# First token tiles as three products of float32r halves

## The diff under test

The patches of each first tile and the token weights are split into a high part, rounded to float32r, and the remainder. ScalarE rounds, GpSimd subtracts for the patches, and VectorE subtracts for the weights (once). TensorE multiplies the high patches with high and low weights side by side (384 columns) and the low patches with the high weights (192 columns), into two column ranges of one bank, which VectorE adds in two operations. The tiles of `tokens_b` and of `last_tokens` stay fp32. To make room, `aout_sb` shares memory with the first stage, and its five loads move from slots 29 to 31 and steps 3 and 4 to steps 3 and 4 alone. The patch buffers are released by the split and not by the product.

```diff
-        aout_sb = sb("aout_sb", [128, NATOM, KH, D], F32)
+        wsp = sb("wsp", [128, KP, 2 * D], F32R, actx)
+        xah = sb("xah", [128, 2, KP, 128], F32R, actx)
+        xal = sb("xal", [128, 2, KP, 128], F32R, actx)
+        aout_sb = sb("aout_sb", [128, NATOM, KH, D], F32, bctx)
...
 # DMA queue
-            mid_slot.update({29 + a: lambda a=a: load_aout(a) for a in range(3)})
...
-                    eng.wait_ge(toka_done, i + 5)
+                    eng.wait_ge(xal_ready, i + 5)
                     eng.dma_start(xa_sb[:, i % 4], xa[i + 8]).then_inc(ld_xa[i % 4], 16)
...
-            schedule(slot, step, {0: load_classes, 1: load_more, 2: load_rows_c, 3: lambda: load_aout(3),
-                                  4: lambda: load_aout(4), 12: class_out})
+            schedule(slot, step, {0: load_classes, 1: load_more, 2: load_rows_c, 3: lambda: load_aout(0, 3),
+                                  4: lambda: load_aout(3, NATOM), 12: class_out})
...
 # TensorE, tokens_a
-                eng.wait_ge(ld_xa[b], (n // 4 + 1) * 16)
+                if n == 0:
+                    eng.wait_ge(wsp_low, 3)
+                eng.wait_ge(xal_ready, n + 1)
                 if after(n, 2):
                     eng.wait_ge(ha_ready, n - 1)
-                patch_products(ps_a[n % 2], xa_sb[:, b]).then_inc(toka_done, 1)
+                b, out = n % 2, ps_a[n % 2]
+                for k in range(KP):
+                    if k == KP - 1:
+                        eng.matmul(out[:, D:2 * D], xal[:, b, k, :], wsp[:, k, 0:D], start=False, stop=False)
+                    mm = eng.matmul(out[:, 0:2 * D], xah[:, b, k, :], wsp[:, k, :], start=(k == 0), stop=(k == KP - 1))
+                    if k < KP - 1:
+                        eng.matmul(out[:, D:2 * D], xal[:, b, k, :], wsp[:, k, 0:D], start=False, stop=False)
+                mm.then_inc(toka_done, 1)
...
 # ScalarE
+            def high_wtok(k):
+                part = slice(2 * k, 2 * k + 2)
+                eng.wait_ge(ld_first[k], 32)
+                eng.copy(wsp[:, part, 0:D], wtok_sb[:, part, :]).then_inc(wsp_high, 1)
+
+            def high_patches(n):
+                if not valid(n, NB):
+                    return
+                eng.wait_ge(ld_xa[n % 4], (n // 4 + 1) * 16)
+                if after(n, 2):
+                    eng.wait_ge(toka_done, n - 1)
+                eng.copy(xah[:, n % 2], xa_sb[:, n % 4]).then_inc(xah_ready, 1)
...
                 if i == -4:
+                    for k in range(3):
+                        high_wtok(k)
+                    high_patches(0)
                     high_c(0)
+                high_patches(i + 5)
                 high_parts(i + 3)
...
 # GpSimd
+            def low_patches(n):
+                if not valid(n, NB):
+                    return
+                eng.wait_ge(xah_ready, n + 1)
+                eng.tensor_tensor(xal[:, n % 2], xa_sb[:, n % 4], xah[:, n % 2], ALU.subtract).then_inc(xal_ready, 1)
...
                 if i == -4:
+                    low_patches(0)
                     scale_c(0)
                 low_parts(i + 3)
+                low_patches(i + 5)
                 columns_c(i + 2)
...
 # VectorE
+            def low_wtok(k):
+                part = slice(2 * k, 2 * k + 2)
+                eng.wait_ge(wsp_high, k + 1)
+                eng.tensor_tensor(wsp[:, part, D:2 * D], wtok_sb[:, part, :], wsp[:, part, 0:D],
+                                  ALU.subtract).then_inc(wsp_low, 1)
...
                 eng.wait_ge(toka_done, n + 1)
-                eng.tensor_tensor(h[:, 2 * n, :], ps_a[n % 2][:, 0:D], btok_sb[:, :], ALU.add).then_inc(ha_ready, 1)
+                eng.tensor_tensor(h[:, 2 * n, :], ps_a[n % 2][:, D:2 * D], btok_sb[:, :], ALU.add).then_inc(ha_most, 1)
+                eng.wait_ge(ha_most, n + 1)
+                eng.tensor_tensor(h[:, 2 * n, :], ps_a[n % 2][:, 0:D], h[:, 2 * n, :], ALU.add).then_inc(ha_ready, 1)
...
                 if i == -4:
+                    for k in range(3):
+                        low_wtok(k)
                     add_left()
```

More of the change, by code:

```diff
@@ L10 @@
 F16 = mybir.dt.float16
+F32R = mybir.dt.float32r
 U32 = mybir.dt.uint32
@@ L252, in build @@
         warmed = sem("warmed")
+        wsp_high = sem("wsp_high")
+        wsp_low = sem("wsp_low")
+        xah_ready = sem("xah_ready")
+        xal_ready = sem("xal_ready")
+        ha_most = sem("ha_most")
         toka_done = sem("toka_done")
@@ L424, in load_weights, with load_aout @@
                     eng.dma_start(b2_sb[:, :], b2).then_inc(ld_fc2, 16)
-            def load_aout(a):
-                eng.dma_start(aout_sb[:, a], aout[:, a]).then_inc(ld_aout, 16)
+            def load_aout(first, last):
+                for a in range(first, last):
+                    eng.dma_start(aout_sb[:, a], aout[:, a]).then_inc(ld_aout, 16)
             def load_ain1(a, b):
@@ L551, in tokens_a @@
             def tokens_a(n):
-                b = n % 4
                 if not valid(n, NB):
                     return
-                eng.wait_ge(ld_xa[b], (n // 4 + 1) * 16)
+                if n == 0:
+                    eng.wait_ge(wsp_low, 3)
+                eng.wait_ge(xal_ready, n + 1)
                 if after(n, 2):
                     eng.wait_ge(ha_ready, n - 1)
-                patch_products(ps_a[n % 2], xa_sb[:, b]).then_inc(toka_done, 1)
+                b, out = n % 2, ps_a[n % 2]
[6 more added lines that the diff above has]
+                mm.then_inc(toka_done, 1)
             def tokens_b(n, first, last):
```

## What the kernel has to compute

```python
patches = x.reshape(B, C, Hp, PH, Wp, PW).transpose(0, 2, 4, 1, 3, 5).reshape(B, Hp * Wp, 768)
h = einsum('bnp,ep->bne', patches, W) + b            # 32 images, 196 x 192
h = concatenate([h, txt], axis=1)                    # 32 x 273 x 192
h = h + causal_attention(layernorm(h))               # q = k = v
h = h + ffn(layernorm(h))                            # gelu MLP 192-768-192; routed pairs for 6 class rows
```

## The kernel as it stood

| | before |
|---|---|
| median of 3 runs | 431.75 us (431.12 to 433.16) |
| profiled execution, its own time | 433.18 us |
| profiled execution, span of the trace | 431.4 us |
| TensorE busy | 416.9 us, 97% |
| VectorE busy | 294.7 us, 68% |
| ScalarE busy | 249.0 us, 58% |
| GpSimd busy | 172.0 us, 40% |
| fp32 products of the first tiles (L541, xa_sb) | 384 records, 69.3 us busy |
| chain that ended last: TensorE | 89% of the span |

### One profiled run, no edit

One profiled execution on the slowest core, in us unless ns is written; L12 is line 12 of the kernel. 1 busy time (PEld: TensorE's weight loads), 2 busy tenths in 40 slices (PEclk: granted clock), 3 DMA queues, 4 the chain that ended last, 5 costly groups with the idle time before them and its releaser, 6 DMA issues.

```text
span 431.4 us, 9573 instructions
## 1 busy us (share of the span) xinstructions
PE 416.9 (97%) x3526; PEld 346.5 (80%) x3526; DVE 294.7 (68%) x860; ACT 249.0 (58%) x498; POOL 172.0 (40%) x258
## 2 busy tenths in 40 slices
PE   7986999999999999999999999999999999999996
PEld 6976999989999999855669597697777766667786
DVE  0556789889898888745888356576388777666553
ACT  1243544466555654679765747737466777666662
POOL 2345533345666466730255042242235433444100
PEclk9999899999999999999999899999999999999999
DMA  7998699868999965866675240330521233332111
GB/s 215 238 236 184 148 250 224 189 163 179 192 195 208 199 174 116 157 189 136 155 90 153 39 129 2 74 74 0 74 58 39 53 74 74 87 74 64 44 32 59
DMA packets 80145, 54.40 MB, mean 126 GB/s; under 512 B 64355, under 2 KB 70348, under 8 KB 80003
## 3 DMA queue, kind: packets, MB, share of 16 engines
q1 hardware_dynamic: 80099, 53.80, 55.6%
HBM read 30.66 MB, written 7.94 MB: 89 GB/s over the span
## 4 chain that ended last, share of the span: by engine, by line
PE 89%; DMA 3%; ACT 2%; issue 2%; SPq 2%; DVE 1%; POOL 0%; DVEq 0%; ACTq 0%
PE bank L541 21%; PE bank L765 8%; PE bank L767 8%; PE bank L766 8%; PE bank L741 5%; PE bank L743 5%; PE bank L742 5%; PE bank L744 5%; PE bank L745 5%; PE bank L599 3%; PE bank L602 3%; PE bank L823 2%; DMA xt<-v 2%; PE bank L601 2%; PE bank L806 2%
## 5 line engine op out<-in xcount | busy, mean ns | idle before, releaser
L1389 DVE SCALAR_TENSOR_TENSOR glo<-g,up,ghi 128x512 f16<-128x512 f32 (+2 forms) x108 | 82.3, 768 | 65.8 <-ACT ghi L955 65.7
L946 ACT ACTIVATE g<-bank,b_sb,down 128x512 f32<-128x512 f32 (+2 forms) x108 | 81.0, 753 | 45.7 <-PE bank L745 45.6
L765 PE MATMUL bank<-w2hi,ghi 128*128 128x192 f16 (+2 forms) x414 | 101.9, 246 | 0.0
L766 PE MATMUL bank<-w2lo,ghi 128*128 128x192 f16 (+2 forms) x414 | 101.8, 246 | 0.0
L767 PE MATMUL bank<-w2hi,glo 128*128 128x192 f16 (+2 forms) x414 | 101.8, 246 | 0.0
L955 ACT ACTIVATE ghi<-g,up 128x512 f16<-128x512 f32 (+2 forms) x108 | 75.0, 699 | 0.0
L541 PE MATMUL bank<-wtok_sb,xa_sb 128*128 128x192 f32 x384 | 69.3, 331 | 1.4 <-DMA xa_sb<-in_xa 1.4
L541 PEld LDWEIGHTS bank<-wtok_sb,xa_sb 128*128 128x128 f32 x384 | 61.9, 191 | 1.8 <-DMA xa_sb<-in_xa 1.7
L1093 POOL TENSOR_TENSOR v<-x,v 128x512 f16<-128x512 f32 (+2 forms) x18 | 20.6, 1143 | 91.7 <-ACT v L918 91.7
L1078 POOL TENSOR_TENSOR v<-x,v 128x384 f16<-128x384 f32 x32 | 29.2, 912 | 57.0 <-ACT v L891 57.0
L599 PE MATMUL bank<-v,pp 128*128 128x193 f16 x160 | 37.3, 249 | 6.2 <-issue 4.6
(11 more groups left out here) (186 smaller groups left out, 857.0 us busy)
## 6 DMA issues: line engine op xcount, KB each, us to landing
xa_sb<-in_xa SPq DMA_DIRECT2D x32, 384.0 KB, 3.6
xb_sb<-in_xb SPq DMA_DIRECT2D x16, 384.0 KB, 5.1
out_ab<-h SPq DMA_DIRECT2D x15, 384.0 KB
aout_sb<-in_aout SPq DMA_DIRECT2D x5, 576.0 KB, 4.9
h<-in_txtb SPq DMA_DIRECT2D x16, 90.0 KB, 4.1
xt<-v SPq DMA_TRANSPOSE x82, 3.7
ain_sb<-in_ain SPq DMA_DIRECT2D x2, 576.0 KB, 5.4
ain_sb<-in_ain SPq DMA_DIRECT2D x3, 288.0 KB, 3.3
```

The lines of the kernel that those rows point to most:

```text
L765: eng.matmul(out, hi, w2hi[:, q, :], start=(q == 0), stop=False)
L766: eng.matmul(out, hi, w2lo[:, q, :], start=False, stop=False)
L946: eng.activation(g32[:, u % 4, 0:N], ps_f1[u % 4][:, 0:N], ACT.Gelu, bias=b1_sb[:, q:q + 1], scale=down[:, 0:1]).then_inc(gelu_done, 1)
L1389: eng.scalar_tensor_tensor(glo[:, s % 2, q, 0:N], g32[:, u % 4, 0:N], up[:, 3:4], ghi[:, s % 2, q, 0:N], ALU.mult, ALU.subtract).then_inc( ...
```

## Timing with the edit

Change in run time: +8.2%.

The changed kernel takes 466.91 us (465.85 to 469.38), against 431.74 us before: ratio 1.0818, interval 1.0768 to 1.0868, 35 us slower. The prediction said 445 us with a range of 429 to 462, so the direction was right and the time lies outside the range.

A forecast was written before the change was run, and what follows sets the result against it. The prediction took GpSimd's once-per-image loop with VectorE and ScalarE to set the beat, not TensorE. Losses of 7, 5, 3 and 2.5 us, less perhaps 4 us of slack, gave 431.75 + 13 = 445 us, range 429 to 462.

The forecast's parts named there:

- GpSimd's subtraction inside a loop: First stage, once per image: VectorE, ScalarE and GpSimd wait on each other; an added 128x768 subtraction makes GpSimd hold the beat.
- The operation: GpSimd's added 128x768 subtraction for the patches: about 1.7 us, at the rate of its 128x384 subtraction, 0.89 us.
- the bare loop: Loop of an image without other GpSimd work: waits and operations sum to 5.2 us, against TensorE's beat of 5.08 us.
- gains nothing: Even an image without other work on GpSimd was to gain nothing, its loop taking 5.2 us.
- The loop's delays over the stage: GpSimd's loop from 80 to 170 us: 3, 7 and 5 us more, less perhaps 4 us; 11 us forecast.
- slack in the buffers: Buffers ahead of the scores were to absorb perhaps 4 us of the loop's delays.
- The start: Start of the kernel: 2.5 us more, since the first tile now waits for both splits.
- The gain on TensorE: First-tile product falls from 2.01 to about 1.5 us: 0.5 us for each of 32 images, 16 us if nothing else holds the beat.
- The faster side: GpSimd's subtraction takes about 1 us, delays fit in slack, TensorE's gain shows in half the images: 425 us; chance of faster 0.18.
- The slower side: On TensorE a float32r product of 192 columns costs as much as fp32: tile 2.9 us, kernel about 460 us.
- the main sum: Whole kernel: 431.75 us before plus 13 us for loop delays and start, less buffer slack, giving 445 us.

## Afterwards

### Why the prediction was right in direction and short in size

**The main cause is GpSimd's subtraction inside a loop, as forecast.** The prediction said that the 128x768 subtraction would stand in a loop that runs once for each image (VectorE normalises, ScalarE rounds, GpSimd subtracts, splits the patches, makes the scale for VectorE's next normalising) and that this loop, not TensorE, would set the beat. Runs bear it out: with five of the six K blocks left out of the subtraction (0.46 us in place of 1.81) the time fell from 466.9 to 446.1 us, and with the splits kept but the plain fp32 product and the single addition put back it stayed at 469.5 us.

**The operation and the bare loop were sized rightly.** Forecast 1.7 us and 5.2 us; measured 1.81 us and 5.13 us. One mark for each image, the start of GpSimd's operation on `v`, shows what the images cost; the lag is how much later a mark comes than in the kernel before. From the mark of image 7 to that of image 15, where GpSimd has less other work, the kernel took 45.2 us against 43.5, close to the "gains nothing" of the forecast.

**The loop's delays over the stage were the term that was short by most: 11 us forecast, 21.4 us measured** (from a lag of 16.0 us at image 7 to 37.4 at image 31). The forecast added 3, 7 and 5 us for the stretches from 80 to 170 us and took 4 us off for slack in the buffers. The slack was no term at all: an image with a weight split of 1.75 us took 6.90 us, the 5.13 of the bare loop and the 1.75. And the stretches were too low. For 110 to 140 us the forecast had 6.3 us for each image, from GpSimd's busy time; the six images from 17 to 23 took 6.90 us each, against 5.21 before, so they lost about 10 us and not 7. Each of the six had 1.2 to 1.9 us of other work on GpSimd, and in two of them it waited 1.92 and 2.11 us for VectorE and ScalarE in place of 1.39. The part of the stage that the sum left out, behind 170 us by the clock of the old kernel, cost 1.7 us more.

**The start was the second step that failed: 2.5 us forecast, about 10 us measured.** With images 0 to 3 left plain the kernel took 458.6 us, a ratio of 1.0592 in place of 1.0818, which is 10 us of 432. The forecast counted one operation on ScalarE and one on GpSimd ahead of the first tile, and those did come: it started 3.3 us later (12.62 against 9.28). It missed that the second tile's rounding stands, in ScalarE's program order, behind work that waits for the first tile, so that tile two came 7.0 us late (20.27 against 13.28), and that TensorE, busy for 16.4 of the 25 us, ran at a granted clock of 0.55 to 0.84 in four of the five windows of 5 us from 10 to 35 us, where it had 1.00 before. Its lower level, 1.2 GHz, made the product of one block take 0.53 us in place of 0.285.

**The images from 4 to 7 were put at nothing.** The forecast had no term between the start and 80 us. With images 0 to 3 plain the lag still grew from 1.7 us at image 3 to 5.6 at image 7; with the subtraction cut to a sixth from image 6 on as well, it was 2.3 us at image 7.

**The gain on TensorE was over-sized, without effect.** Forecast 0.5 us for each tile by counting columns against fp32; measured 0.2 to 0.3 us (1.71 to 1.82 us against 2.01). It was to be lost behind the loop, and was. Even with the loop shortened and the start plain the kernel took 439.5 us, 1.3% more than before, so the gain does not show there either; what holds that last 1.3% was not separated. The Trainium skill ("FP8 and Floating Point Precision", TensorE Precision Notes) says that true fp32 takes four passes through the array. The trace agrees: 0.335 us for one block of 192 columns before (2.01 / 6) is four times the 0.083 us between fp16 matmuls of 193 columns. Three products, at a quarter each, would by that be 1.5 us, an estimate; the measured 1.71 to 1.82 us decide.

**The other paths.** The faster side that the prediction named, 425 us by a subtraction of about 1 us and slack that absorbs the delays, failed on both of its conditions. The slower side that it named, 192 float32r columns at the price of fp32, did not happen either: they take 0.08 us from start to start, where fp32 took 0.335. (By its own prices that tile is 3.0 us, not 2.9, and the terms of the main sum add up to 13.5 us, not 13; neither matters.) The time of 467 us came from the forecast mechanism, with a start, a run-up and a loop that cost more.

### What to carry to other kernels

Work given to an engine with 60% idle time is not free when that engine stands in a loop across engines: add the new operation to the loop, wait by wait, compare the sum with the beat, and where it is the longer take no slack off: here an image with one more operation took longer by the whole of it. Follow the first two or three items through the program order of every engine by itself: here nothing covered the serial chain of the start, an operation placed behind a wait delayed all that followed, and TensorE's granted clock fell as well. Before moving an operation into another engine's idle time, look in a trace for whether the two engines run such a pair at the same time at all.

### What the runs showed of the hardware that was not expected

VectorE and GpSimd exclude each other for some pairs. With the subtraction placed beside the normalising, VectorE's fp32 TENSOR_SCALAR of 128x192 took up to 1,944 ns, median 374, ending as GpSimd's 1.80 us TENSOR_TENSOR ended. VectorE's additions out of a PSUM bank were not held: in the same run one started at 138.59 and one at 138.98, under a subtraction that ran from 138.01 to 139.84, and each took its usual 0.36 us. The Trainium skill ("SBUF — State Buffer", Who interferes with whom) says that the two engines share a port pair, that `tensor_scalar` can take it in one of its two-port modes, and that a VectorE instruction with at most one SBUF input outside those modes doesn't contend. The trace agrees on both counts. The same section says that whoever issues first holds the pair for its whole instruction. These rows do not decide that: in the pair shown VectorE's record begins at 143.63, 0.02 us ahead of GpSimd's, and yet it is VectorE that waits.

The 384-column float32r matmul took 0.20 us to the next start and the 192-column one 0.08 us. The fp16 matmuls of 273 columns in the same slot start 0.1175 us apart (104.11 to 104.58 for four); at that rate 384 columns would be 0.165 us and 192 columns 0.083 us, an estimate, so the wide one is some 0.03 us over and the narrow one is not. Each has a weight load of 128x128 fp32 beside it that the profile shows with 0.19 us. Whether that load is what the wide product waits for wasn't tried.
